# Shared-key attention: the three score products of a head stacked as 48 rows of one contraction

## The diff under test

A head's three products become one matmul with a contraction of 48 rows: queries stacked as high, low, high (QST), keys as high, high, low (KA, KB). Heads 0 to 3 of each half m lie in rows 0 to 47, heads 4 to 7 in rows 64 to 111. An s slot is now two matmuls of 256 columns (one head, both halves of its query rows), a t slot one of 512 columns and the row-maximum matmul, over 64 rows. An item x0 to x7 issues 8 matmuls where it had 14. The masked copies of the queries go; the split queries are stored to DRAM (512 KB a batch) and read back as twelve DMAs of 64 KB, in two halves m of six. The wait for the maxima's row moves behind the first matmul of a t slot. The stored order of the maxima and exponentials follows the new heads. The code is cut to its core:

```diff
+                groups = self.IDF[:].rearrange("p (r c) -> p r c", r=2)
+                for k, (first, n) in enumerate(((2 * DK, DK), (0, 2 * DK), (0, 3), (32, 3))):
+                    nc.vector.tensor_reduce(self.STACK[:, k:k + 1], groups[:, :, first:first + n], AX.XY, ALU.add).then_inc(marks, 1)
...
+                nc.vector.tensor_tensor(self.STACK[:, 4:5], self.STACK[:, 0:1], self.STACK[:, 1:2], ALU.subtract).then_inc(marks, 1)
...
-            QE = sb("q_by_parity", [P, 2, 2, 2, 2, S], F32R)
+            QST = sb("q_stacked", [P, 2, 8, S], F32R)
             KF = sb("k", [P, 2, S])
-            KS = sb("k_high_low", [P, 2, 2, S], F32R)
-            KT = sb("k_stationary", [P, 2, 2, S], F32R)
-            KE = sb("k_by_parity", [P, 2, 2, 2, S], F32R)
+            KX = sb("k_rounded", [P, S], F32R)
+            KY = sb("k_marked", [P, S])
+            KA = sb("k_moving", [P, 2, S], F32R)
+            KB = sb("k_stationary", [P, 2, S], F32R)
...
+            def exp_slot(t):
+                return 8 * (t // 8) + 4 * (t // 4 % 2) + 2 * (t % 2) + t // 2 % 2
...
+                def store(s):
+                    b, _, n = s
+                    sp.wait_ge(qs_ready, 2 * b + 2)
+                    sp.dma_start(self.q_rows[n], QS[:, n].bitcast(F32)).then_inc(q_out, 16)
+
+                def stack(s, m):
+                    b, j, n = s
+                    sp.wait_ge(q_out, 16 * b + 16)
+                    if known(b, 2):
+                        sp.wait_ge(st_ready, 8 * (4 * (j - 1) + (2 * n + m + 1)))
+                    elif known(b, 1):
+                        sp.wait_ge(q_in[m], 96)
+                    heads = self.q_rows[n].rearrange("(e h d) k m s -> e k m d h s", e=2, h=4)
+                    for e in range(2):
+                        for k, part in enumerate((0, 1, 0)):
+                            first = 64 * e + DK * k
+                            sp.dma_start(QST[first:first + DK, n, 4 * m:4 * m + 4].bitcast(F32), heads[e, part, m]).then_inc(q_in[m], 16)
...
                 def prologue():
                     for b in range(2):
                         ctx(started(b))
+                    store(started(0))
+                    stack(started(0), 0)
+                    stack(started(0), 1)
+                    store(started(1))
+                    stack(started(1), 0)
 
                 def step(s):
+                    if there(s[0], "NM1"):
+                        stack(at(s, 1), 1)
                     if there(s[0], "p0"):
                         ctx(at(s, 2))
+                        store(at(s, 2))
+                        stack(at(s, 2), 0)
 
                 steps(sp.Fori, prologue, step, lambda s: None)
...
                     hold(n)
-                    g.tensor_copy(KS[:, n, 0], KF[:, n]).then_inc(ks_ready, 1)
-                    for e in range(2):
-                        g.tensor_scalar(KE[:, n, 0, e], KF[:, n], self.PAIR[:, e:e + 1], 1.0, ALU.mult, ALU.mult).then_inc(ke_ready, 1)
-                    pool.wait_ge(ks_ready, 2 * b + 1)
-                    g.tensor_tensor(KS[:, n, 1], KF[:, n], KS[:, n, 0], ALU.subtract).then_inc(ks_ready, 1)
-                    pool.wait_ge(ks_ready, 2 * b + 2)
+                    g.tensor_scalar(KX[:], KF[:, n], self.STACK[:, 4:5], 1.0, ALU.mult, ALU.mult).then_inc(kx_ready, 1)
+                    g.tensor_scalar(KY[:], KF[:, n], self.STACK[:, 0:1], 1.0, ALU.mult, ALU.mult).then_inc(kx_ready, 1)
+                    pool.wait_ge(kx_ready, 2 * b + 2)
                     hold(2 + n)
-                    for e in range(2):
-                        g.tensor_scalar(KE[:, n, 1, e], KS[:, n, 1], self.PAIR[:, e:e + 1], 1.0, ALU.mult, ALU.mult).then_inc(ke_ready, 1)
+                    g.tensor_tensor(KA[:, n], KY[:], KX[:].bitcast(F32), ALU.subtract).then_inc(ka_ready, 1)
 
                 def split(s):
-                    b, _, n = s
+                    b, j, n = s
                     freed(pool, at(s, -2), "p1")
                     if known(b, 2):
-                        pool.wait_ge(sc_ready, 16 * (b - 1))
-                        pool.wait_ge(qt_ready, 3 * (b - 1))
+                        for m in range(2):
+                            pool.wait_ge(q_in[m], 96 * (b - 1))
                     hold(8 + n)
                     g.tensor_copy(QS[:, n, 0], QF[:, n]).then_inc(qs_ready, 1)
                     pool.wait_ge(qs_ready, 2 * b + 1)
-                    g.tensor_tensor(QS[:, n, 1], QF[:, n], QS[:, n, 0], ALU.subtract).then_inc(qs_ready, 1)
-
-                def queries(s):
+                    g.tensor_tensor(QS[:, n, 1], QF[:, n], QS[:, n, 0].bitcast(F32), ALU.subtract).then_inc(qs_ready, 1)
+
+                def stationary(s):
                     b, _, n = s
-                    pool.wait_ge(qs_ready, 2 * b + 2)
-                    pool.wait_ge(ks_ready, 2 * b + 2)
+                    pool.wait_ge(ka_ready, b + 1)
                     if known(b, 2):
                         pool.wait_ge(st_ready, 16 * (b - 1))
                     hold(4 + n)
-                    for e in range(2):
-                        g.tensor_scalar(QE[:, n, :, :, e, :].rearrange("p h m s -> p (h m) s"), QS[:, n].rearrange("p h m s -> p (h m) s"),
-                                        self.PAIR[:, e:e + 1], 1.0, ALU.mult, ALU.mult).then_inc(qt_ready, 1)
-                    g.tensor_copy(KT[:, n], KS[:, n]).then_inc(qt_ready, 1)
+                    g.tensor_copy(KB[:, n], KA[:, n]).then_inc(kb_ready, 1)
...
                 def step(s):
                     i = s[0]
                     if there(i, "s0"):
-                        queries(at(s, 1))
+                        stationary(at(s, 1))
                         ones(at(s, 1))
+                    if there(i, "p0"):
+                        split(at(s, 2))
+                    if there(i, "s0"):
                         neg_max(s, 0)
                     if there(i, "p0"):
-                        split(at(s, 2))
                         keys(at(s, 2))
...
-                    s_.activation(EX[:, t], st_bank[bank(n, t)], ACT.Exp).then_inc(exp_done, 1)
+                    s_.activation(EX[:, exp_slot(t)], st_bank[bank(n, t)], ACT.Exp).then_inc(exp_done, 1)
...
                 def row_max(s, u):
                     b, _, n = at(s, 1)
-                    m, t, r = u // 8, u // 4 % 2, (u + 2) % 4
+                    m, e, h = u // 8, u % 2, u % 8 // 2
                     dve.wait_ge(sc_ready, 16 * b + u + 1)
                     if u % 8 == 0 and known(b, 1):
                         dve.wait_ge(nm_step, 8 * (b - 1) + 4 * m + 4)
-                    v.tensor_reduce(NM[:, :, t, r, m], sc_bank[bank(n, u)].rearrange("p (e k) -> p e k", e=2),
+                    v.tensor_reduce(NM[:, h % 2, :, 2 * e + h // 2, m], sc_bank[bank(n, u)].rearrange("p (t k) -> p t k", t=2),
                                     AX.X, ALU.max, negate=True).then_inc(sc_used, 1)
...
                 def scores(s, u):
                     b, j, n = at(s, 1)
-                    m, t, r = u // 8, u // 4 % 2, (u + 2) % 4
+                    m, e, h = u // 8, u % 2, u % 8 // 2
                     if u == 0:
-                        pe.wait_ge(qs_ready, 2 * (b + 1))
-                        pe.wait_ge(ke_ready, 4 * (b + 1))
+                        pe.wait_ge(ka_ready, b + 1)
+                    if u % 8 == 0:
+                        pe.wait_ge(q_in[m], 96 * b + 96)
                     done = 16 * b + before(n, u)
                     if known(b, 1) or u > 2:
                         pe.wait_ge(sc_used, done)
-                    rows = slice(32 * r, 32 * r + 32)
-                    for k, (x, y) in enumerate(PARTS):
-                        i = mm(sc_bank[bank(n, u)], QS[rows, n, x, m, t * P:(t + 1) * P], KE[rows, n, y].rearrange("p e k -> p (e k)"),
-                               start=k == 0, stop=k == 2, skip_group_check=True)
-                        if k == 2:
+                    rows = slice(64 * e, 64 * e + 3 * DK)
+                    for t in range(2):
+                        i = mm(sc_bank[bank(n, u)][:, t * S:(t + 1) * S], QST[rows, n, 4 * m + h, t * P:(t + 1) * P], KA[rows, n],
+                               start=True, stop=True, skip_group_check=True)
+                        if t == 1:
                             i.then_inc(sc_ready, 1)
                         yield
 
                 def scores_t(s, u):
                     b, j, n = s
-                    m, c, r = u // 8, u // 4 % 2, u % 4
+                    m, c, h, e = u // 8, u // 4 % 2, u // 2 % 2, u % 2
                     if u == 0:
-                        pe.wait_ge(qt_ready, 3 * (b + 1))
+                        pe.wait_ge(kb_ready, b + 1)
+                    done = 16 * b + before(n, u)
+                    if known(b, 1) or u > 2:
+                        pe.wait_ge(exp_done, done)
+                    rows = slice(64 * e, 64 * e + 3 * DK)
```

(69 more changed lines are left out.)

## The program it belongs to

```python
# first: k = v = context, biases; second: keys are the rows of the context nearest to each query row
qp = (q @ Wq + bq).reshape(b, s, 16, 16).transpose(0, 2, 1, 3)
kp = k @ Wk + bk
vp = v @ Wv + bv
attn = softmax(einsum('bhqd,bkd->bhqk', qp, kp), axis=-1)
out = einsum('bhqk,bkd->bhqd', attn, vp).transpose(0, 2, 1, 3).reshape(b, s, d)
return out @ Wo + bo
```

## Where the time went without the edit

| what | value |
|---|---|
| time, median of 3 runs | 4319.21 us (4314.52 to 4323.41) |
| span of the profiled execution | 4321.8 us |
| PE busy | 3937.6 us (91%) |
| DVE busy | 2373.4 us (55%) |
| ACT busy | 1993.4 us (46%) |
| POOL busy | 1238.6 us (29%) |
| PE in 400 to 700 us, inside the first attention | 283.59 of 300 us, granted clock 0.98 |
| PE in 1700 to 2000 us, inside the second | 286.07 of 300 us, granted clock 1.00 |
| SEL matmuls (line 826; 16 a step) in those 300 us | 200 and 180, so 24.0 and 26.7 us a step |

### Its profile

One profiled execution on the slowest core, in us unless ns is written; L12 is line 12 of the kernel. 1 busy time (PEld: TensorE's weight loads), 2 busy tenths in 40 slices (PEclk: granted clock), 3 DMA queues, 4 the chain that ended last, 5 costly groups with the idle time before them and its releaser, 6 DMA issues. The chain is left out here.

```text
span 4321.8 us, 86485 instructions
## 1 busy us (share of the span) xinstructions
PE 3937.6 (91%) x29034; PEld 2736.6 (63%) x29034; DVE 2373.4 (55%) x5366; ACT 1993.4 (46%) x3548; POOL 1238.6 (29%) x2992
## 2 busy tenths in 40 slices
PE   5999999756668999999979999999899999999999
PEld 3555555434445555555536666666588888888888
DVE  5666666589965666666536666666533332333333
ACT  2555555478843555555525555555322222222222
POOL 3545454200003444444325555555200000000000
PEclk8999999878878999999969999999899999999999
DMA  3000000000000000000000000000200000000000
GB/s 98 13 10 12 10 12 10 27 1 0 0 14 11 10 10 10 10 10 10 3 10 16 19 21 22 19 19 20 96 16 30 15 29 15 15 29 15 29 15 15
DMA packets 79356, 80.34 MB, mean 19 GB/s; under 512 B 4880, under 2 KB 76560, under 8 KB 79248
## 3 DMA queue, kind: packets, MB, share of 16 engines
q1 hardware_dynamic: 79248, 78.91, 5.7%
HBM read 53.73 MB, written 25.17 MB: 18 GB/s over the span
## 5 line engine op out<-in xcount | busy, mean ns | idle before, releaser
L658 DVE TENSOR_REDUCE a_neg_max<-psum 128x2 f32<-128x512 f32 x512 | 329.0, 684 | 242.2 <-PE psum L804 229.2
L556 ACT ACTIVATE c_exps<-psum 128x512 f32<-128x512 f32 x512 | 277.9, 595 | 284.2 <-PE psum L826 282.4
L658 DVE TENSOR_REDUCE c_neg_max<-psum 128x2 f32<-128x512 f32 x512 | 328.8, 684 | 126.6 <-PE psum L804 123.1
L1343 DVE TENSOR_REDUCE d_neg_max<-psum 128x2 f32<-128x256 f32 (+1 forms) x512 | 261.1, 552 | 204.5 <-PE psum L1482 202.2
L556 ACT ACTIVATE a_exps<-psum 128x512 f32<-128x512 f32 x512 | 277.9, 595 | 192.6 <-PE psum L826 192.3
L1244 ACT ACTIVATE d_exps<-psum 128x512 f32<-128x512 f32 (+1 forms) x512 | 223.4, 488 | 224.4 <-PE psum L1509 222.7
L2434 PE MATMUL psum<-e_hidden_l,e_e_l_high 128*128 128x512 f32 x1024 | 321.0, 395 | 0.0
L804 PE MATMUL psum<-c_k_by_parity,c_q_high_low 32*128 32x512 f32 x1536 | 282.6, 440 | 9.5 <-DVE c_neg_max L658 8.2
L823 PE MATMUL psum<-c_q_by_parity,c_k_stationary 32*128 32x512 f32 x1536 | 279.3, 441 | 4.7 <-ACT c_exps L556 2.7
L804 PE MATMUL psum<-a_k_by_parity,a_q_high_low 32*128 32x512 f32 x1536 | 275.1, 438 | 9.0 <-DVE a_neg_max L658 7.7
L823 PE MATMUL psum<-a_q_by_parity,a_k_stationary 32*128 32x512 f32 x1536 | 275.2, 434 | 5.4 <-ACT a_exps L556 3.4
(11 more groups left out here) (386 smaller groups left out, 9759.8 us busy)
## 6 DMA issues: line engine op xcount, KB each, us to landing
x_all<-in_x_dram SPq DMA_DIRECT2D x4, 2048.0 KB, 16.1
a_ctx<-in_ctx_t_dram SPq DMA_DIRECT2D x32, 256.0 KB, 2.7
c_ctx<-in_ctx_t_dram SPq DMA_DIRECT2D x32, 256.0 KB, 2.7
x_rows<-d_x SPq DMA_DIRECT2D x32, 256.0 KB, 2.2
out_dram<-d_y SPq DMA_DIRECT2D x32, 256.0 KB, 2.2
e_x<-x_rows SPq DMA_DIRECT2D x16, 512.0 KB, 4.3
e_y<-out_dram SPq DMA_DIRECT2D x16, 512.0 KB, 4.0
out_dram<-e_y SPq DMA_DIRECT2D x16, 512.0 KB, 3.2
```

Source lines behind the costliest of these rows:

```text
L556: s_.activation(EX[:, t], st_bank[bank(n, t)], ACT.Exp).then_inc(exp_done, 1)
L658: v.tensor_reduce(NM[:, :, t, r, m], sc_bank[bank(n, u)].rearrange("p (e k) -> p e k", e=2), AX.X, ALU.max, negate=True).then_inc(sc_used, 1)
L1343: v.tensor_reduce(NM[:, :, t, r, m], sc_bank[bank(n, u)][:, 0:512 if t else 256].rearrange("p (e k) -> p e k", e=2), AX.X, ALU.max, negate ...
```

## On the chip

The kernel now needs 0.6% less time.

| kernel | median | ratio to before, 95% interval |
|---|---|---|
| before | 4321.31 us (4314.52 to 4327.31, 4 runs) | |
| after | 4295.20 us (4294.97 to 4296.65, 4 runs) | 0.994 [0.9926, 0.9954] |

What follows compares the result with a forecast made beforehand. TensorE was taken as the limit in both attentions, busy 95% at a granted clock of 0.98 and 1.00. 4319 less 115 for shorter items, plus 10 for prologues, was put at 4212 us, range 4120 to 4310.

Steps and rivals of the forecast that it cites:

- the 0.78 us wait of TensorE: Before the row-maximum transposes TensorE already waits 0.78 us for GpSimd, after VectorE; the item ahead was to gain nothing.
- 0.85 to 1.0 us: Forecast length of one x item as four rounds on two row groups, from 1.13 us, saving 0.15 to 0.3 us.
- The way of the queries through DRAM: Copy, split, store and six reads for the next batch: 9.5 us, to fit narrowly within some 11.5 us.
- The danger that was named as strongest: Twelve small DMAs in sequence stretch the chain past 15 us; steps wait 3 us: 4395 us; chance of slower 0.14.
- The saving of all items: Seven shorter items save about 1.5 to 2 us a step, over 64 steps 100 to 130 us.
- 10 us for the way through DRAM: Added cost of 5 us for each of the two prologues and some steps that wait.

## Looking back

### Why the prediction was wrong

The forecast was 4212 us, 107 us faster. The kernel took 4295.20 us, 26 us faster.

**Main cause.** The shorter score items saved about 100 us at an equal clock, and a granted clock of 1.2 GHz for some 3 us of most steps took about four fifths of it back. At the turn of each step TensorE waits for VectorE's last row maxima and then for GpSimd, which splits the maxima before they are transposed. In the changed kernel it works only 1.78 of the 3.38 us there, and in the next 3.79 us its granted clock is 0.55. The 16 value matmuls that fall there take 3.33 us and not 1.92 us. Over the attentions the clock fell from 0.98 and 1.00 to 0.94 and 0.94. With matmuls of no use put into those waits the changed kernel ran at 1.00 there and took 4200.15 us.

**The size of it, two ways.** From the traces: time at 1.2 GHz rose from 4% to 12% in the first attention and from nothing to 12% in the second. Half of that is lost where TensorE is the limit: 4% of the 23.5 us of a step and 6% of 27.3 us, over 32 steps each, 82 us. From the runs: filling the waits gave 95 us to the changed kernel and 1 us to the kernel before.

**The step of the prediction that failed.** It read the 0.78 us wait of TensorE ahead of the transposes of the row maxima and said only that the item ahead of it gains nothing. Its sum held the durations at full clock and no term for the clock. It did not ask what the shorter items would do to the clock, although the kernel before already had 0.98 in the first attention, with the fall in the same place. The kernel before, first attention, from the item that opens a step to the end of the first value matmuls:

```profile
623.11:626.27 3.16, 1.97 (x16) 0.96 (x15) 2.88 (x8) 1.32 (x4) 1.41 (x8) 0.92 0.00 0
626.27:628.80 2.53, 2.53 (x16) 0.93 (x20) 0.42 (x1) 0.96 (x2) 2.53 (x3) 0.50 0.00 0
```

TensorE worked 1.97 of 3.16 us, and the clock was 0.50 after it. In the kernel before, the value matmuls behind such a turn were slow at 10 of 32 steps of the first attention, and nothing behind it was in the full steps of the second. With items of 8 matmuls in place of 14 there was a slow stretch at 25 of 32 steps of the first attention and at 28 of the second.

**What stays open.** With the idle time at the turn filled the clock did not fall (the value matmuls behind it were slow at no step of the first attention); why it falls behind one turn and not behind another is not shown. In the changed kernel two turns with the same 1.78 us of work in 3.38 us were followed by 1.00 (from 561.63 us) and by 0.55 (from 607.23 us). In the kernel before, the turn ahead of the one above had less work, 1.70 of 2.92 us, and kept its clock. So less work at the turn is one account of why the falls became more frequent, and where in time the turns fall, which the shorter steps moved as well, is another. No run tells them apart.

The Trainium skill, on its page "TensorE: Matmul & The Clock Gate", in the section "HAM oscillation — how this bites in real kernels", tells of a kernel whose clock drops again in every tile, because TensorE waits there for data. By that rule a step with a wait long enough starts its next work at half rate, each time. These traces agree that the fall repeats at most steps (0.55, then 1.00). They differ in the wait: no single one of the step shown was longer than 1.02 us, and the fall followed a stretch of three short waits (0.36, 0.22 and 1.02 us) around little work. The measurement decides.

**What was right.**

- An item takes 0.90 us, where 0.85 to 1.0 us were forecast from 1.13 us. Two row groups of 64 overlap: four matmuls of 256 columns in an item take 0.24 us together (602.70 to 602.94), while eight of 256 columns over all 128 rows take 1.93 us (600.43 to 602.36), 0.24 us each. The weight load of each takes 0.185 us and does not lengthen them. The page "TensorEngine Tiling (Array Packing)" of the Trainium skill, section "Key Properties", says that different tiles can load weights and multiply in parallel; these starts agree.
- The way of the queries through DRAM fits behind the other work. The store lands in 2.7 us and the reads in 2.3 us each. The danger that was named as strongest was twelve small DMAs one behind another. They were issued so, in 7.87 us, but nothing was lost by it: without store and reads for 30 of 32 batches the kernel took 4294.44 us, the same.

**The sum.** The saving of all items was put at 100 to 130 us, taken as 115 us. From its own 0.15 to 0.3 us an item, seven items and 64 steps give 67 to 134 us; the measured 0.23 us give 103 us. With both kernels filled alike the two attentions differ by 100 us, and the kernels by 116 us (4316.33 and 4200.15 us). That 116 is near the 115 of the forecast is in part luck. The sum as written also comes to 4214 us, not 4212 us.

**A cost that did not come.** The prediction added 10 us for the way through DRAM ahead of the first step of each attention. The first values matmul starts at 87.5 us, where it started at 94.2 us, and from the last of the first attention to the first of the second it is 507 us, where it was 511 us. So these parts became shorter, not longer. Which part of the change did that was not tried.

### What to carry to other kernels

When a change shortens TensorE's work between waits that other engines set, add a term for its clock: look at the granted clock just behind each wait in the profile of before. A value below 1.00 in only some of the steps is a warning: here a change that left less work there made it most steps. Test it with matmuls of no use in the wait, which here turned 0.6% into 2.7%. Real work in their place, such as a projection or a value product, would be better still; that was not tried.

### What the runs showed of the hardware

- In the changed kernel a granted clock of 0.55 came after waits of at most 1.02 us each, in a stretch with 1.78 us of work in 3.38 us. Two steps earlier a stretch with the same rows was followed by 1.00. In the second attention, 2.36 us of work in 3.31 us (14 matmuls) was followed by 0.64, and 2.33 us in 3.06 us (20 matmuls, kernel before) by 1.00. What decides between them was not tried.
- Matmuls of no use, added where TensorE waited, made the changed kernel 95 us faster (4295.20 to 4200.15 us). Six of them a step, those of 512 columns, put in the middle of a step alone, made it 25 us slower (4320.09 us).
- With the queries' traffic at 66 GB/s or 11 GB/s the step was 23.5 us in both: strided reads of 64 KB, twelve a step, did not disturb the engines.
